# Loads of x, batch-norm steps and convolution weights re-ordered at the head of a two-layer diffusion and deformable-convolution kernel

**Profiler page.** One profiled execution on the slowest core, in us unless ns is written; L12 is line 12 of the kernel. 1 busy time (PEld: TensorE's weight loads), 2 busy tenths in 40 slices (PEclk: granted clock), 3 DMA queues, 4 the chain that ended last, 5 costly groups with the idle time before them and its releaser, 6 DMA issues.

```text
span 101.3 us, 2145 instructions; the slowest of 8 cores (99.5 to 101.3 us)
## 1 busy us (share of the span) xinstructions
PE 88.4 (87%) x812; PEld 74.3 (73%) x812; DVE 64.1 (63%) x141; ACT 41.0 (40%) x84; POOL 19.3 (19%) x42
## 2 busy tenths in 40 slices
PE   5959999999799999999999998769899999997700
PEld 3159985999698988769678897657787888876500
DVE  0067597579759999999937803999991945233200
ACT  3102647776434660000033674547964454621000
POOL 4001950001209440000007289400000000000000
PEclk9999999999999999999999999999999999999985
DMA  1889200000000000000000216975544320000230
GB/s 64 90 221 281 97 0 0 6 0 0 0 3 0 0 0 6 0 0 0 0 0 3 69 41 180 211 161 114 104 102 104 61 67 0 6 0 0 51 64 5
DMA packets 6501, 5.35 MB, mean 53 GB/s; under 512 B 2338, under 2 KB 5880, under 8 KB 6488
## 3 DMA queue, kind: packets, MB, share of 16 engines
q1 hardware_dynamic: 5816, 4.27, 18.6%
q0 software_dynamic: 416, 0.75, 3.0%
q10 hardware_dynamic: 256, 0.16, 0.5%
HBM read 4.55 MB, written 0.63 MB: 51 GB/s over the span
## 4 chain that ended last, share of the span: by engine, by line
PE 54%; DVE 25%; issue 6%; ACT 4%; DMA 4%; POOL 1%; SPq 1%; DVEq 0%
PE banks L1346 35%; PE banks L1349 20%; DMA taps<-taps_in 4%; DVE weights L967 3%; DVE prod L888 2%; DVE coef L953 1%; DVE banks L847 1%; DVE prod L870 1%; DVE prod L907 1%; POOL out_sums L537 1%; ACT squares L1210 1%; DVE hats_x L942 1%; SPq L437 1%; DVE banks L769 1%; DVE banks L767 1%
## 5 line engine op out<-in xcount | busy, mean ns | idle before, releaser
L1346 PE MATMUL banks<-ones 128*128 128x128 f32 (+1 forms) x66 | 14.7, 382 | 1.0 <-DVE ones L684 1.0
L1349 PE MATMUL banks<-const,prod 128*128 128x128 f32 x102 | 14.3, 280 | 0.0
L1346 PE MATMUL banks<-turned,sources 112*64 112x96 f32 x192 | 12.2, 256 | 1.0 <-ACT turned L1227 0.9
L1227 ACT ACTIVATE turned<-banks 112x384 f32<-112x384 f32 x24 | 10.1, 489 | 6.8 <-PE banks L1349 6.8
L1346 PEld LDWEIGHTS banks<-ones 128*128 128x128 f32 x66 | 11.0, 248 | 2.4 <-issue 1.2
L1349 PEld LDWEIGHTS banks<-const,prod 128*128 128x128 f32 x102 | 11.1, 142 | 2.2 <-DVE prod L869 0.7
L1346 PEld LDWEIGHTS banks<-turned,sources 112*64 112x64 f32 x192 | 10.8, 136 | 2.6 <-ACT turned L1227 1.8
L1346 PE MATMUL banks<-conv_w,xT 128*128 128x192 f32 (+2 forms) x60 | 10.8, 338 | 0.0
L1346 PEld LDWEIGHTS banks<-conv_w,xT 128*128 128x128 f32 x60 | 9.8, 190 | 1.1 <-issue 0.5
L1349 PE MATMUL banks<-const,weights 128*112 128x128 f32 x72 | 9.8, 277 | 1.0 <-DVE weights L967 1.0
L967 DVE TENSOR_TENSOR weights<-coef,hats_x 128x1008 f32<-128x1008 f32 (+2 forms) x9 | 9.8, 1086 | 0.3
(11 more groups left out here) (200 smaller groups left out, 151.1 us busy)
## 6 DMA issues: line engine op xcount, KB each, us to landing
sources<-image SPq DMA_DIRECT2D x24, 84.0 KB
sources<-image POOLq DMA_DIRECT2D x8, 84.0 KB, 3.5
const<-const_in SPq DMA_DIRECT2D x1, 448.0 KB, 6.0
const<-const_in SPq DMA_DIRECT2D x1, 320.0 KB, 5.2
off_w<-offw_in SPq DMA_DIRECT2D x1, 202.5 KB, 6.0
filt<-filt_in SPq DMA_DIRECT2D x1, 192.0 KB, 5.6
image<-xc SPq DMA_DIRECT2D x3, 64.0 KB, 2.5
out_dram<-x1b SPq DMA_DIRECT2D x4, 48.0 KB, 1.8
```

Source lines behind the costliest of these rows:

```text
L1227: act.activation(turned[g % 2][0:WINDOW, c * THREE:(c + 1) * THREE], scratch(c, g)[0:WINDOW, 0:THREE], ACT.Relu)\
L1346: return pe.matmul(dst, lhsT, rhs, start=start, stop=stop, skip_group_check=True)
L1349: return pe.matmul(dst, data, moved, start=start, stop=stop, is_transpose=True, skip_group_check=True)
```

**Timings so far.**

| what | us |
|---|---|
| time, median of 3 runs | 102.49 (101.64 to 103.05) |
| the profiled execution's own time | 103.3 |
| span of its slowest core (of the eight) | 101.3 (99.5 to 101.3) |
| busy: TensorE, VectorE, ScalarE, GpSimd | 88.4, 64.1, 41.0, 19.3 |
| x's four transfers issued, by SyncE and by ScalarE | 0.73 to 1.57, 0.73 to 1.62 |
| TensorE's two bank presets (four records of 512 columns) | 1.05 to 4.83 |
| x's sum on VectorE, then on TensorE | 5.45 to 6.13, from 6.18 |
| sums of squares on VectorE | 8.38 to 9.07 |
| first layer's convolution matmuls, 50 and 10 | 17.85 to 26.70, 27.78 to 29.74 |
| image written: issued by SyncE, by GpSimd | 55.88 to 58.23, 56.47 to 57.20 |
| first reads of it issued by SyncE | 59.55 |

**Computes.**

```python
x = x + L0(_gn(x))              # group norm, 2 channels a group, over the whole image
x = x + L1(_gn(x))
# L0: g, g1 = relu(bn(dwconv(h, wg))), relu(bn(dwconv(h, wg1)))    3x3 depthwise
#     gy, gx = sobel(h)
#     Dx, Dy = 1 / (gy*gy/4 + 1), 1 / (gx*gx/4 + 1)
#     five steps of h = D * (c0*h0 - 2*E*h + cm_x*roll_x(h) + cp_x*roll_x'(h) + cm_y*roll_c(h) + cp_y*roll_c'(h)) + D*2*DT*h_in
#     relu(bn_out(h))
# L1: 3x3 convolution to 27 offsets and masks a pixel, bilinear samples of 9 taps at
#     the shifted places, times sigmoid(mask), times filt (9 x 64 x 64)
```

**Patch.**

- x comes by two transfers of 128 KB, one issued by SyncE and one by ScalarE, in place of four of 64 KB; the image goes out by one of SyncE in place of three of SyncE and one of GpSimd. Each is described by side, row and 2 KB.
- VectorE's first operation after `ones` is the sum of x; the epsilon is added to the batch norm's variance by ScalarE's bias and, on VectorE, later into a tile of its own.
- The steps of the batch norm are fewer and are put between the steps of x's scale.
- `conv_w` is written by VectorE, in six pieces ("cell"), in place of GpSimd.
- One bank preset stands behind x's sum and one behind the variance's sums; warm-ups are 7, 2, 4 in place of 0, 8, 3.

```diff
-WARM_UP = (0, 8, 3)
+WARM_UP = (7, 2, 4)
...
-rows1+0 bnpa+0 mean1+0 bnpa2+0 rowsq1+0 bnpb+0 bnpc+0 shw+0 var1+0 scale1+0 dif+0 dhalo+0 edges1+0 t+0 den+0 bnout+0 diff+0
+rows1+0 mean1+0 bnpa+0 rowsq1+0 bnpb+0 var1+0 scale1+0 dif+0 dhalo+0 edges1+0 cell+0 t+0 den+0 cell+1 cell+2 cell+3 diff+0 cell+4 cell+5
...
-        def load_side(engine, i, loaded):
-
-            engine.dma_start(x1[i * H:(i + 1) * H, :],
-                             x_in[:, i * WC:(i + 1) * WC]).then_inc(loaded, 16)
+        def sides_of(tensor, row, column, width, first, count):
+
+            return bass.AP(tensor=tensor.tensor, offset=tensor.offset + row * width + column + first * WC,
+                           ap=[[WC, count], [width, H], [1, WC]])
+
+        def load_sides(engine, first, count):
+
+            engine.dma_start(x1[first * H:(first + count) * H, :], sides_of(x_in, 0, 0, W * C, first, count)).then_inc(s_x, 16)
 
...
-        def write_side(engine, s, s_image):
+        def write_image(engine):
 
             engine.wait_ge(*emptied("sum2"))
-            engine.dma_start(image[3:3 + H, (3 + s * WS) * C:(3 + (s + 1) * WS) * C],
-                             xc2[s * H:(s + 1) * H, :]).then_inc(s_image, 16)
+            engine.dma_start(sides_of(image, 3, 3 * C, IMAGE_W * C, 0, SIDES), xc2[:, :]).then_inc(s_image, 16)
 
...
-            engine.wait_ge(s_image, 16 * (SIDES - 1))
-            engine.wait_ge(s_image_pool, 16)
+            engine.wait_ge(s_image, 16)
...
-            for i in (0, 1):
-                load_side(sp, i, s_x)
+            load_sides(sp, 0, 2)
...
-            for s in range(SIDES - 1):
-                write_side(sp, s, s_image)
+            write_image(sp)
...
-            def conv_weights(g, dh):
-
-                pool.wait_ge(s_gate_taps, 1)
-                pool.wait_ge(s_const[MASK], 16)
-                first = (3 * g + dh) * REACH
-                pool.tensor_tensor(conv_w[:, g, dh, :].rearrange("p (a c) -> p a c", c=C),
-                                   same_c.unsqueeze(1).to_broadcast([P, REACH, C]),
-                                   taps[:, first:first + REACH].unsqueeze(2).to_broadcast([P, REACH, C]), ALU.mult)\
-                    .then_inc(s_conv_w, 1)
...
-            for g in (0, 1):
-                for dh in ROW_ORDER:
-                    conv_weights(g, dh)
...
-            write_side(pool, SIDES - 1, s_image_pool)
...
-                dve.wait_ge(s_x, 16 * SIDES)
+                dve.wait_ge(s_x, 16 * 2)
...
-            def scale(which, dst):
-
-                i = which - 1
-                rstd, tmp = grstd[i][:, :], gtmp[i][:, :]
-                dve.wait_ge(*emptied(f"sq{which}"))
-                seq(dve.reciprocal(rstd, rstd))
-                seq(dve.tensor_tensor(tmp, rstd, rstd, ALU.mult))
-                seq(dve.scalar_tensor_tensor(tmp, tmp, -0.5, gve[i][:, :], ALU.mult, ALU.mult))
-                seq(dve.scalar_tensor_tensor(rstd_ps[i], tmp, 1.5, rstd, ALU.add, ALU.mult))
-                return dve.tensor_tensor(dst, grouped(xc[i][:, :]), per_group(rstd_ps[i], WS), ALU.mult)
+            def scale_1():
+
+                rstd, tmp = grstd[0][:, :], gtmp[0][:, :]
+                dve.wait_ge(*emptied("sq1"))
+                dve.reciprocal(rstd, rstd).then_inc(s_rstd, 1)
+                shifts_of_bn()
+                dve.wait_ge(s_rstd, 1)
+                dve.tensor_tensor(tmp, rstd, rstd, ALU.mult).then_inc(s_rstd, 1)
+                gate_taps().then_inc(s_gate_taps, 1)
+                dve.wait_ge(s_bn_out, 1)
+                gate_shifts()
+                dve.wait_ge(s_rstd, 2)
+                dve.scalar_tensor_tensor(tmp, tmp, -0.5, gve[0][:, :], ALU.mult, ALU.mult).then_inc(s_rstd, 1)
+                dve.wait_ge(s_rstd, 3)
+                dve.scalar_tensor_tensor(rstd_ps[0], tmp, 1.5, rstd, ALU.add, ALU.mult).then_inc(s_rstd, 1)
+                dve.wait_ge(s_rstd, 4)
+                dve.tensor_tensor(grouped(xn[:, :]), grouped(xc[0][:, :]), per_group(rstd_ps[0], WS), ALU.mult).then_inc(s_xn, 1)
+                dve.wait_ge(s_gate_taps, 1)
 
...
-            def set_constants():
-
-                dve.memset(ones[:, :], 1.0 / (H * W * GROUP_SIZE)).then_inc(s_ones, 1)
+            gamma, beta, mean, var = (bn[:, i, :] for i in range(4))
+            scale_3, shift_3, root_3, var_3 = (a[:, :] for a in (bn_scale, bn_shift, bn_root, bn_var))
+
+            def roots_of_bn():
+
                 dve.wait_ge(s_taps, 16)
-                dve.tensor_scalar(bn[:, 3, :], bn[:, 3, :], BN_EPS, None, ALU.add).then_inc(s_gate_ve, 1)
-
-            gamma, beta, mean, var = (bn[:, i, :] for i in range(4))
-
-            def bn_scales():
-
-                scale, shift = bn_scale[:, :], bn_shift[:, :]
+                dve.tensor_scalar(var_3, var, BN_EPS, None, ALU.add)
                 dve.wait_ge(s_gate_sd, 1)
-                seq(dve.reciprocal(scale, scale))
-                seq(dve.tensor_tensor(shift, scale, scale, ALU.mult))
-
-            def bn_scales_refined():
-
-                scale, shift = bn_scale[:, :], bn_shift[:, :]
-                seq(dve.scalar_tensor_tensor(shift, shift, -0.5, var, ALU.mult, ALU.mult))
-                seq(dve.scalar_tensor_tensor(scale, shift, 1.5, scale, ALU.add, ALU.mult))
-                seq(dve.tensor_tensor(scale, scale, gamma, ALU.mult))
-
-            def bn_shifts():
-
-                scale, shift, gate_scale = bn_scale[:, :], bn_shift[:, :], bn_scale[:, 0:2]
-
-                seq(dve.tensor_scalar(gate_scale, gate_scale, 0.5, None, ALU.mult))
-                seq(dve.tensor_tensor(shift, scale, mean, ALU.mult))
-                seq(dve.scalar_tensor_tensor(shift[:, 0:2], beta[:, 0:2], 0.5, shift[:, 0:2], ALU.mult, ALU.subtract))
+                seq(dve.reciprocal(root_3, root_3))
+                dve.tensor_tensor(scale_3, gamma, root_3, ALU.mult)
+                seq(dve.tensor_tensor(shift_3, root_3, root_3, ALU.mult))
+
+            def scales_of_bn():
+
+                seq(dve.scalar_tensor_tensor(shift_3, shift_3, -0.5, var_3, ALU.mult, ALU.mult))
+                seq(dve.scalar_tensor_tensor(scale_3, shift_3, 1.5, scale_3, ALU.add, ALU.mult))
+                seq(dve.tensor_tensor(shift_3, scale_3, mean, ALU.mult))
+
+            def shifts_of_bn():
+
+                return dve.tensor_tensor(shift_3, beta, shift_3, ALU.subtract).then_inc(s_bn_out, 1)
 
             def gate_taps():
 
-                gate_scale = bn_scale[:, 0:2]
                 of_gate = taps[:, 0:TAPS].rearrange("p (g k) -> p g k", g=2)
-                dve.tensor_tensor(of_gate, of_gate, gate_scale.unsqueeze(2).to_broadcast([P, 2, TAPS // 2]), ALU.mult)\
-                   .then_inc(s_gate_taps, 1)
+                return dve.scalar_tensor_tensor(of_gate, of_gate, 0.5, scale_3[:, 0:2].unsqueeze(2).to_broadcast([P, 2, TAPS // 2]),
+                                                ALU.mult, ALU.mult)
 
             def gate_shifts():
 
                 dve.wait_ge(s_const[MASK], 16)
-
-                dve.scalar_tensor_tensor(shift_w[:, :, :], every_col(same_c, 2), float(H * W * GROUP_SIZE // SIDES_OF_C),
+                dve.scalar_tensor_tensor(shift_w[:, :, :], every_col(same_c, 2), 0.5 * H * W * GROUP_SIZE / SIDES_OF_C,
                                          bn_shift[:, 0:2].unsqueeze(2).to_broadcast([P, 2, C]), ALU.mult, ALU.mult)\
                    .then_inc(s_shift_w, 1)
 
-            def output_shift():
-
-                dve.tensor_tensor(bn_shift[:, 2:3], bn[:, 1, 2:3], bn_shift[:, 2:3], ALU.subtract).then_inc(s_bn_out, 1)
+            def conv_weights(k):
+
+                g, dh, n = k // 3, ROW_ORDER[k % 3], REACH
+                first = (3 * g + dh) * n
+                cells = conv_w[:, g, dh, :].rearrange("p (a c) -> p a c", c=C)
+                dve.tensor_tensor(cells, same_c.unsqueeze(1).to_broadcast([P, n, C]),
+                                  taps[:, first:first + n].unsqueeze(2).to_broadcast([P, n, C]), ALU.mult).then_inc(s_conv_w, 1)
 
...
-            load_side(act, 2, s_x)
-            load_side(act, 3, s_x)
+            load_sides(act, 2, 2)
             act.wait_ge(s_scalars, 1)
             prepare()
-            act.wait_ge(s_gate_ve, 1)
-            act.activation(bn_scale[:, :], bn[:, 3, :], ACT.Sqrt).then_inc(s_gate_sd, 1)
+            act.wait_ge(s_taps, 16)
+            act.activation(bn_root[:, :], bn[:, 3, :], ACT.Sqrt, bias=bn_eps).then_inc(s_gate_sd, 1)
...
+            def preset_bank(of_engine):
+
+                written = ones[:, :].unsqueeze(1).to_broadcast([P, PAIRS, P])
+                mm(of_engine, ones[:, :], written, True, True).then_inc(s_preset_bank, 1)
...
-                    written = ones[:, :].unsqueeze(1).to_broadcast([P, PAIRS, P])
-                    for of_engine in (bank("conv1"), source(0)):
-                        ins = mm(of_engine, ones[:, :], written, True, True)
-                    ins.then_inc(s_preset_bank, 1)
                     warm_up(WARM_UP[0])
```

(28 more changed lines are left out.)

**Outcome.** Change in run time: +8.0%.

| | before | after |
|---|---|---|
| time, median | 102.66 us (101.64 to 103.05, 4 runs) | 110.97 us (110.25 to 112.79, 4 runs) |
| ratio to before | | 1.0799 (95% interval 1.0745 to 1.0852) |
| profiled execution: time, slowest core's span, the time's excess over it | 103.3, 101.3, 2.0 | 112.79, 108.8, 4.0 |

The change made the kernel 8% slower. Medians are of all executions; a ratio leaves out those in which one die ran at a lower clock, so that the two can differ by some 2%.

A forecast was written before the change was run, and what follows sets the result against it. The prediction took one chain up to TensorE's start on normalized x, then VectorE and TensorE alternating, as the bound. 102.5 - 2.7 + 0.95 gave about 100.8, set to 100.7 us for a warmer clock; range 99.4 to 102.0.

The forecast's parts named there:

- The removed wait: Start: VectorE idles 4.38 us before summing x; without that wait the sum reaches TensorE near 4.3 instead of 6.18, 1.9 gained.
- The start up to the normalized x: TensorE starts on normalized x at 11.5 to 12.5 us instead of 14.21, held by preset and warm-ups; 2.7 us gained.
- the faster of the two speeds that I had named: TensorE's preset, warm-ups and bias: about 14 units of 0.47 us, or half that, from near 8.2 us on.
- The 0.1 us that I took for a warmer clock: Start of the kernel: leaning to a warmer clock moved the forecast from about 100.8 to 100.7 us.
- The steps of 32 elements: Scale of x: 0.65 us each beside GpSimd's weight writes, about 0.2 without; 0.3 to 0.7 us gained after interleaved batch-norm steps.
- Given back by the weights on VectorE: Six weight writes of some 0.45 us: 0.85 lost ahead of force term and x coefficients, about 0.1 at later weights; 0.95 total.
- The image's single write: Image output: frees SyncE and GpSimd and may land earlier, but no transfer ends a wait in the chain; 0 us.
- The sum of the re-ordering alone: Whole kernel: 2.7 us gained at the start less 0.95 given back by the weights, 102.5 to about 100.8 us.
- The way to the slow side that I named: TensorE's lower clock through preset and warm-ups holds it to 14.2 us, weights starve convolutions: 103.5 us; chance of slower 0.04.

**Why the prediction was wrong.**

The main cause of the measured slowdown is how the two transfers of x are described. Their outermost count is 2, the two sides, and then at most two to four pieces of 2 KB of a queue are under way at once, against 10 to 18 with the four loads of before. VectorE's sum of x, without which nothing starts, began at 10.1 to 11.9 us on the eight cores, against 4.8 to 5.5 before and about 3.5 with the four loads in the re-ordered kernel. Put alone into the kernel before, the two transfers took it to 108.72 us (ratio 1.0547). With four loads of the old size and an outermost count of 2 it was 108.54 (1.0517), with an outermost count of 16 it was 104.12 (1.0097). In the changed kernel, the same two transfers with an outermost count of 64 gave 104.72 in place of 110.97, and the four loads put back gave 104.86.

Why a small outermost count leaves so few pieces under way is not shown; the traces don't name the DMA engine of a piece. The counts go in order: over the cores of these runs at most 2 to 4 pieces of a queue at once with an outermost count of 2, 5 or 6 with 4 (the image's write), 10 to 16 with 16, 10 to 18 with 32 and 11 to 20 with 64.

Point by point:

- The removed wait. I read that x would have landed by 3.9 us and took that over to the two transfers, as if only bytes and issue mattered. This is the step that failed, and the outcome with it: with the two transfers VectorE waited 9.9 us for x, and its sum began at 10.9. With the old loads the step holds: x's sum started at 3.47 us and reached TensorE at 4.21 (I had said 4.3).
- The start up to the normalized x: I expected 2.7 us gained. With loads and image writes put back it was 3.5 on the slowest cores (14.21 to 10.72) and 2.8 in the median of the eight. I had expected TensorE to be held by its bank preset and warm-ups to 11.5 or 12.5. They did hold it, 0.9 us beyond the end of the scale of x at 9.86, but they began at 7.55 instead of 8.2 and took 3.2 us, the faster of the two speeds that I had named; both stand in the trace of before, where eight warm-ups took 3.76 us on five cores and 2.03 on three. The 0.1 us that I took for a warmer clock has no measure of its own: the granted clock of before was 1.00 up to 14 us on all eight cores, at both speeds. Before, this start lay anywhere between 12.0 and 14.2 us, late on the cores on which TensorE still ran slowly (0.63 against 0.41 us for the two matmuls of x's sum), so a part of the gain is TensorE's speed at that time; whether the seven warm-ups ahead of x's sum bring it is not shown, as they were never changed alone. The steps of 32 elements fell from 0.65 to 0.18 us once GpSimd wrote nothing beside them, as expected.
- Given back by the weights on VectorE: I said 0.95 us, it was 0.7 (slowest cores, up to the `edge` matmuls); TensorE's wait there grew from 0.62 to 1.03 us.
- The image's single write: I said 0, and it held. Its pieces took 4.3 us instead of 2.2 to start, but no core's chain of waits shows it. With and without it, cores of the same mean granted clock had the same span within 0.1 us (98.1 and 98.0 at 0.992, 98.1 and 98.1 at 0.985); the ratios (1.008 and 0.9985) alone would leave up to 1 us.
- The sum of the re-ordering alone, 1.75 us gained, came out near: loads and writes put back, and the program ends moved, the kernel took 101.01 us, ratio 0.9816 (0.9721 to 0.9911), which is 1.9 us of 102.6, with an interval from 0.9 to 2.9. On the slowest cores the two terms were 3.5 and 0.7, whose difference is larger, so that the agreement is closer than the terms are.
- A term was missing. VectorE's and TensorE's lists grew by 6 and 8 instructions, and the excess of the time over the slowest core's span from 2.0 to 3.9 us, with two instruction packets of 8 KB that start 1.8 to 2.9 us after the end. 250 and 248 instructions added where they are never executed brought it back to 2.15 us and took the kernel, with loads and image writes put back, from a ratio of 0.9985 to 0.9816. This eats what the re-ordering gains.
- The way to the slow side that I named, TensorE kept at its lower clock by the start, did occur on four cores (on the slowest a granted clock of 0.50 from 8.0 us on, after 3.6 us without work), but behind the late x. The stretch from the sum on TensorE to the normalized x was 6.8 to 8.3 us on the eight cores instead of 6.5; on the four without a fall in the granted clock it was 7.0 to 7.8, so what the granted clock took of it is not shown. And x alone came 6.5 to 8.4 us later than with the four loads.

In ratios to before: the re-ordering is worth -0.018, the place of the program ends +0.017, the image's write between 0 and +0.01 by the ratios (0.001 by the cores), and x's description the rest, +0.072 over the changed kernel with the four loads put back (1.0799 against 1.008). In the kernel before the same description cost less, +0.055; there x's sum had stood behind the taps and began at about 5 us anyway, not at 3.5. The range was too narrow on the slow side because every term was priced from rows of before, and the one transfer whose shape changed had no row.

**What to carry to other kernels.**

Before merging transfers, look at the outermost count of the side in HBM after joinable steps are joined. Here bytes, pieces and issuers stayed the same while the number of pieces under way fell from 10 or more to 2 to 4 at most, and the taps behind x in SyncE's queue landed 7.9 us after their issue instead of 3.7. Two sides in one transfer made the kernel before 108.72 us; one transfer a side with 32 rows outermost is what it had at medians of 102.49 to 103.15. When a kernel's cores get faster and its time doesn't, set the time against the slowest core's span before looking for the loss inside.

**What the runs showed of the hardware.**

- With few pieces of x under way (3 in SyncE's queue instead of 18) others of the queue were late: the taps, untouched, landed 7.9 us after their issue instead of 3.7.
- The end of this execution hangs on the program's layout: 250 and 248 instructions that are never executed, added to VectorE's and TensorE's lists, shortened it by 1.7 us (an excess over the slowest span of 2.15 us instead of 3.9). With the longer excess two instruction packets of 8 KB start 1.8 to 2.9 us after the last instruction, in the lengthened kernel one at 1.9 to 2.1, with the lists of before none later than 0.6; no run here shows that an engine waited for one of them.
- With a third count in a load's description the issue took longer: 1.3 to 1.9 us for two loads of 64 KB (2 x 16 and 16 x 2 rows) in place of 0.84 to 0.89 (32 rows).
